# Folding the opening block of a mixture-of-experts and attention kernel into its first feed-forward

## The chip, the cores and the metric

The kernel runs on one core of a Trainium2 chip, and the metric is the time of one execution on the device, in microseconds (us). The core has a matrix engine (TensorE, PE in the profile; its weight loads are PEld), a vector engine (VectorE, DVE), a scalar engine (ScalarE, ACT), GpSimd (POOL) and SyncE (SP), which only issues transfers here. Each follows its own instructions in order and waits for the others by semaphores. Transfers between the chip's memory (DRAM) and the on-chip memory (SBUF) are DMAs; SP and ScalarE have a DMA queue each, and 16 DMA engines serve all queues. Matrix products land in eight banks of a memory of their own (PSUM).

## What is computed

2048 rows of 128 values go through a feed-forward, an attention and the same feed-forward again, each behind a layer norm and added to its input. Everything is float32.

```python
x = x + 0.5 * ffn(layernorm(x))
x = x + attn(layernorm(x))
x = x + 0.5 * ffn(layernorm(x))

def ffn(x):                       # 8 experts, each row uses its best one
    pb = softmax(x @ gate_w + gate_b)
    sel = (index of the largest pb) == expert
    for each expert e:
        h = gelu(x @ w1[e] + b1[e])
        out += (pb * sel)[:, e] * (h @ w2[e] + b2[e])
```

The attention projects to q, k and v, runs a short convolution and a chunked delta rule, two FIR filters on v, and mixes the four branches by a small gate network with its own weights (gW1, gW2). The change touches the attention only in that its constants are loaded and prepared during the first feed-forward.

## The kernel before

The 2048 rows are 16 tiles of 128 rows. `moe_ffn` (L48) is one feed-forward; it is called with rep 0 and rep 1. It computes the layer norm (`moments`, L413, then xr at L311), transposes the rows on TensorE (L220), multiplies by the gate's weights (L212), and VectorE works out for each row the best expert and its place `pos` (L355) in a list sorted by expert. That list, `xsort`, lies in DRAM, one for each rep, 23 tiles of 128 rows of 129 values (the last is the row's number), since each expert's part is padded to whole tiles. GpSimd scatters the 16 tiles into it (L196). SP loads the list back in six groups (xs, L172), and 23 tiles go through the experts: TensorE's first product (L256), gelu on ScalarE (L297), TensorE's second product (L272), the bias added on VectorE (Y, L376), and GpSimd scatters each Y tile to `ysort` (L203). VectorE stages each tile's weights ahead of use (`stage`, L363). At the end SP loads the rows in their own order (G, L177) and VectorE adds them to X (L408).

The pads of both lists must lie in DRAM before rows are scattered over them: `pad` (128 x 23 x 129 values, filled by GpSimd) is stored twice, once for each rep, and in rep 0 GpSimd waits for both stores (`pad_zero`, L192) before its first scatter.

In `program` an opening block stands ahead of `moe_ffn` (L1655 to L1697): SP loads X in one DMA and waits for it, ScalarE loads b1 and the gate's weights, stores the pads and copies the transposed b1, GpSimd makes constants and the pad tile, VectorE zeroes five tiles for the attention's gate (`zero`). A block ends when all engines have ended their part; only then does the next one start.

In rep 0 the feed-forward carries work for the attention (`attn_consts`): `load` (SP, forty small DMAs behind W1, W2 and b2), `make_masks` (GpSimd), `products` (TensorE: the gate's statistics weights, and v's projection joined with its convolution) and `finish` (VectorE: what `products` needs and leaves). `products` stands behind the ranks and ahead of the first expert product on TensorE; `finish` stands ahead of the first `stage` on VectorE. The order on each engine is the order of the code.

Of the kernel before, what the change touches and what calls it, by code (L numbers as in the profile page):

```python
# [47 lines left out]
def moe_ffn(nc, rep, cst, mem, banks, NT, NE, F, load=None, make_masks=None, products=None, finish=None):  # L48
# [14 lines left out]
    with ExitStack() as ctx:  # L63
        def sb(name, shape, dt=F32):
            return ctx.enter_context(nc.sbuf_tensor(f"{name}_{rep}", shape, dt))

        def sem(name):
            return ctx.enter_context(nc.semaphore(f"{name}_{rep}"))
# [91 lines left out]
        with nc.Block() as block:  # L160

            @block.sync
            def _(sp):
                sp.dma_start(W1[:], a["L0_ffn_w1"].rearrange("e d f -> d e f")).then_inc(weights_in, 16)
                sp.dma_start(W2[:], a["L0_ffn_w2"].rearrange("e (j f) d -> f e j d", f=P)).then_inc(weights_in, 16)
                sp.dma_start(b2bc[:], a["L0_ffn_b2"].partition_broadcast(P)).then_inc(weights_in, 16)
                if rep == 0:
                    load(sp)

                sp.wait_ge(scattered, 16 * NT)  # L170
                for c, (g, n) in enumerate(groups):
                    sp.dma_start(xs[:, g:g + n, :], xsort[g * P:(g + n) * P, :].rearrange("(t p) d -> p t d", p=P))\  # L172
                      .then_inc(x_loaded[c], 16)

                sp.wait_ge(y_stored, 16 * MAXT)
                for c in range(NC):
                    sp.dma_start(G[:, c * 4:(c + 1) * 4, :], ysort[c * 4 * P:(c + 1) * 4 * P, :].rearrange("(t p) d -> p t d", p=P))\  # L177
                      .then_inc(x_loaded[c], 16)
                if rep == 1:

                    for c in range(NC):
                        sp.wait_ge(x_done, c + 1)
                        sp.dma_start(mem["out"][:, c * 4:(c + 1) * 4, :], X[:, c * 4:(c + 1) * 4, :]).then_inc(mem["stored"], 16)
                    sp.wait_ge(mem["stored"], 16 * NC)

            @block.gpsimd
            def _(gp):
                gp.iota(xr[:, :, D], [[P, NT]], base=0, channel_multiplier=1, allow_small_or_imprecise_dtypes=True).then_inc(numbered, 1)
                if rep == 0:
                    make_masks(gp)  # L190

                    gp.wait_ge(mem["pad_zero"], 32)  # L192
                gp.wait_ge(numbered, 1)
                gp.wait_ge(pos_ready, 1)
                for t in range(NT):
                    gp.indirect_dma_start(xsort, bass.IndirectOffsetOnAxis(pos[:, t:t + 1], 0),  # L196
                                          xr[:, t, :], None).then_inc(scattered, 16)
                for t in range(MAXT):
                    if t % 4 == 0:

                        gp.wait_ge(xT_ready, t // 4 + 1)
                    gp.wait_ge(y_ready, t + 1)
                    gp.indirect_dma_start(ysort, bass.IndirectOffsetOnAxis(row[:, t:t + 1], 0),  # L203
                                          Y[:, t, :], None).then_inc(y_stored, 16)

            @block.tensor
            def _(pe):
# [6 lines left out]

                for t in range(NT):
                    pe.wait_ge(xn_ready, t + 1)
                    if t % 4 == 0 and t >= 8:

                        pe.wait_ge(xnT_ready, t // 4 - 1)
                    tr = pe.transpose(pT[t // 4 % 2][:, t % 4 * P:(t % 4 + 1) * P], xr[:, t, 0:D], ident[:])  # L220
                    if t % 4 == 3:
                        tr.then_inc(xnT_psum, 1)
                        if t > 4:
                            logits(t // 4 - 1)
                logits(NC - 1).then_inc(gate_done, 1)
# [53 lines left out]
                each_tile(pe, tile_products)  # L279

            @block.scalar
            def _(act):
                act.wait_ge(var_ready, 1)
# [5 lines left out]
                act.activation(ex[:], lg[:], ACT.Exp).then_inc(exp_done, 1)  # L289

# [12 lines left out]
            def _(ve):  # L303
                ch = Chain(ve, cst["dve_steps"])

                moments(ve, X, mem, ch, 0 if rep == 0 else NT - 4, NT)
# [14 lines left out]
                ve.wait_ge(gate_done, 1)  # L321
                ch.step(ve.tensor_tensor(lg[:], pR[:, 0:NT * NE].rearrange("p (t e) -> p t e", e=NE),
# [67 lines left out]
                if rep == 0:  # L390
                    finish(ve)
# [21 lines left out]
def moments(ve, X, mem, ch, first, end):  # L413
# [10 lines left out]
def attn_project(nc, cst, mem, banks, B, L, NH):  # L424
# [7 lines left out]
    with ExitStack() as ctx:  # L432
# [36 lines left out]
        with nc.Block() as block:  # L469
# [121 lines left out]
            def _(gp):  # L591
                gp.wait_ge(beta_ready, 1)
# [874 lines left out]
def attn_consts(nc, stack, cst, a, banks, NH):  # L1467
# [93 lines left out]
    def zero(ve):  # L1561
        for z in (wm, wr, wx, wbr, cst["w2bd"]):
            ve.memset(z[:], 0.0).then_inc(zeroed, 1)
# [43 lines left out]
def program(nc, a):  # L1607
# [7 lines left out]
    with ExitStack() as ctx:  # L1615
# [3 lines left out]
        def sem(name):  # L1619
# [26 lines left out]
        x_in, small_in, pad_zero, pool_step, consts, b1_psum, stored = (sem(n) for n in (  # L1646
            "x_in", "small_in", "pad_zero", "pool_step", "consts", "b1_psum", "stored"))
# [7 lines left out]
        with nc.Block() as block:  # L1655
            @block.vector
            def _(ve):
                zero(ve)

            @block.sync  # L1660
            def _(sp):
                sp.dma_start(X[:], x.rearrange("b (n p) d -> p (b n) d", p=P)).then_inc(x_in, 16)
                sp.wait_ge(x_in, 16)

            @block.scalar
            def _(act):
                act.dma_start(b1rows[:], a["L0_ffn_b1"].rearrange("e (j f) -> (e j) f", f=P)).then_inc(small_in, 16)
                act.dma_start(cst["gw"][:], a["L0_ffn_gate_w"]).then_inc(small_in, 16)
                act.dma_start(cst["gb"][:], a["L0_ffn_gate_b"].partition_broadcast(P)).then_inc(small_in, 16)
                act.wait_ge(consts, 3)  # L1670

                for i in range(2):
                    act.dma_start(xsort[i].rearrange("(t p) d -> p t d", p=P), pad[:]).then_inc(pad_zero, 16)
                act.wait_ge(b1_psum, 1)
                act.activation(b1T[:].rearrange("p e j -> p (e j)"), banks[7][:, 0:NE * FC], ACT.Copy)

            @block.gpsimd
            def _(gp):
                gp.memset(cst["ident"][:], 0.0).then_inc(pool_step, 1)
                gp.memset(pad[:], 0.0).then_inc(pool_step, 1)  # L1680
                gp.memset(cst["ones"][:], 1.0).then_inc(pool_step, 1)
                gp.iota(cst["falling"][:], [[-1, NE]], base=NE, channel_multiplier=0, allow_small_or_imprecise_dtypes=True)
                gp.iota(cst["tilestart"][:], [[P, NT]], base=0, channel_multiplier=0, allow_small_or_imprecise_dtypes=True)
                gp.iota(cst["tileno"][:], [[1, MAXT]], base=0, channel_multiplier=0, allow_small_or_imprecise_dtypes=True)
                gp.wait_ge(pool_step, 3)
                gp.affine_select(out=cst["ident"][:], in_=cst["ident"][:], compare_op=ALU.not_equal, fill=1.0,
                                 base=0, pattern=[[-1, P]], channel_multiplier=1).then_inc(consts, 1)
                gp.iota(pad[:, :, D], [[P, MAXT]], base=NT * P, channel_multiplier=1, allow_small_or_imprecise_dtypes=True).then_inc(consts, 1)

                gp.affine_select(out=cst["before"][:], in_=cst["ones"][:], compare_op=ALU.is_gt, fill=0.0,  # L1690
                                 base=0, pattern=[[1, P]], channel_multiplier=-1).then_inc(consts, 1)

            @block.tensor
            def _(pe):
                pe.wait_ge(small_in, 48)
                pe.wait_ge(consts, 3)
                pe.transpose(banks[7][:, 0:NE * FC], b1rows[:], cst["ident"][0:NE * FC, 0:NE * FC]).then_inc(b1_psum, 1)  # L1697

        moe_ffn(nc, 0, cst, mem, banks, NT, NE, F, load, make_masks, products, finish)
        start.close()  # L1700
        with ExitStack() as attn:
# [9 lines left out]
            with ExitStack() as delta:  # L1711
# [6 lines left out]
                attn_project(nc, cst, mem, banks, B, L, NH)  # L1718
# [26 lines left out]
```

## Time and profile before

| | |
|---|---|
| median of 3 runs | 652.96 us (651.89 to 653.84) |
| the profiled execution, first to last instruction | 652.8 us |
| TensorE busy | 447.6 us, 69% |
| VectorE busy | 432.0 us, 66% |
| GpSimd busy | 288.0 us, 44% |
| ScalarE busy | 211.9 us, 32% |
| DMA | 29.79 MB, 32702 packets |

The profile is one execution. A busy share is a mean over stages with different limits, so what a change in one stage is worth has to be read in that stage, from the order of the instructions and from what ended each idle time. In rows of the timeline an arrow in brackets names what the engine waited for last; "SPq" and "ACTq" are the instructions with which SP and ScalarE issue DMAs. A DMA's issue is short; its landing, the time from issue until its semaphore is raised, is shown apart.

### The profile page before, as it was taken

The numbers are of one execution on the slowest core, as the hardware profiler recorded it, in microseconds if no ns is written. First come the engines' busy times: TensorE is split into PE (matmuls) and PEld (weight loads), VectorE is DVE, ScalarE is ACT, GpSimd is POOL, SyncE is SP. The second block draws the span as 40 slices with busy tenths as digits, with TensorE's granted clock in tenths as the row PEclk, the third lists the DMA queues.
The fourth block names the chain that finished last, engine by engine and source line by source line (L and its number), as shares of the span: only waits on it lengthen the run. The fifth ranks groups of instructions, "written<-read, shape, count | busy, mean of one in ns | idle before, by whom it ended". The sixth has DMA issues, their size and how long they took to land. (4 is left out here: it accounts for less than half of the span.)

```text
span 652.8 us, 10786 instructions
## 1 busy us (share of the span) xinstructions
PE 447.6 (69%) x3904; PEld 331.6 (51%) x3905; DVE 432.0 (66%) x925; ACT 211.9 (32%) x436; POOL 288.0 (44%) x219
## 2 busy tenths in 40 slices
PE   0705889279755777766658899999599747009991
PEld 0602889246444566654534455557344436008891
DVE  5432654379648899899989966668917884505543
ACT  1300355244545699111110000002746532004550
POOL 5254144200169999999999600000202310352441
PEclk9999899777975799756665555556898955558997
DMA  9944010200000000000000000000630008123114
GB/s 178 307 128 122 29 38 33 81 2 0 0 2 3 3 4 3 1 1 0 1 1 1 0 1 0 1 1 2 141 70 0 1 1 253 57 59 92 34 33 145
DMA packets 32702, 29.79 MB, mean 46 GB/s; under 512 B 6800, under 2 KB 25776, under 8 KB 32656
## 3 DMA queue, kind: packets, MB, share of 16 engines
q1 hardware_dynamic: 23904, 20.98, 11.6%
q10 hardware_dynamic: 6256, 3.06, 3.0%
q0 software_dynamic: 2496, 5.13, 2.4%
q8 instruction: 30, 0.49, 0.3%
q14 instruction: 16, 0.13, 0.1%
HBM read 16.54 MB, written 9.21 MB: 39 GB/s over the span
## 5 line engine op out<-in xcount | busy, mean ns | idle before, releaser
L966 POOL TENSOR_TENSOR XN<-XN,d_TAP 128x1024 f32<-128x1024 f32 x38 | 91.6, 2410 | 3.0
L297 ACT ACTIVATE hT<-bank,b1s 128x128 f32<-128x128 f32 x184 | 52.1, 372 | 117.2 <-PE bank L256 112.0
L203 POOL DMA_INDIRECT ysort<-Y,row x46 | 44.7, 973 | 74.8 <-DVE Y L376 68.6
L962 POOL TENSOR_TENSOR d_TAP<-VP,firl 128x1024 f32<-128x1024 f32 x38 | 73.8, 1942 | 3.0
L272 PE MATMUL bank<-W,hT 128*128 x368 | 50.7, 281 | 6.0 <-ACT hT L297 5.8
L989 DVE SCALAR_TENSOR_TENSOR FL<-VP,firl,FL 128x256 f32<-128x256 f32 x80 | 54.0, 690 | 0.8
L866 PE MATMUL bank<-d_U,K 32*128 32x128 f32 x128 | 50.7, 497 | 4.8 <-DVE d_U L1054 4.7
L196 POOL DMA_INDIRECT xsort<-xr,pos x32 | 31.3, 979 | 49.1 <-DVE pos L355 39.9
L256 PE MATMUL bank<-xT,w1s 128*128 (+1 forms) x368 | 50.8, 283 | 2.8 <-DVE xT L399 2.8
L272 PEld LDWEIGHTS bank<-W,hT 128*128 128x128 f32 x368 | 45.3, 194 | 8.4 <-issue 8.3
L256 PEld LDWEIGHTS bank<-xT,w1s 128*128 128x128 f32 x368 | 46.4, 198 | 3.7 <-DVE xT L399 3.2
L866 PEld LDWEIGHTS bank<-d_U,K 32*128 32x128 f32 x128 | 31.8, 307 | 29.9 <-DVE d_U L1054 20.7
L1352 POOL TENSOR_TENSOR m_DSQ<-DEL 128x512 f32<-128x512 f32 x4 | 4.1, 1042 | 92.0 <-POOLq L751 89.4
L943 ACT ACTIVATE d_TMP<-bank 128x512 f32<-128x512 f32 x4 | 2.4, 598 | 118.6 <-PE bank L887 118.6
L858 PE MATMUL bank<-d_SB,QT 128*32 128x128 f32 x128 | 40.6, 421 | 0.0
L916 ACT ACTIVATE d_BD<-d_TP 32x512 f32<-32x512 f32 x64 | 40.2, 628 | 0.9
L1017 DVE TENSOR_TENSOR d_BD<-bank,quarter 128x2048 f32<-128x2048 f32 x16 | 36.5, 2288 | 5.8 <-PE bank L744 5.8
L815 PE MATMUL bank<-QT,KT 32*128 32x128 f32 x128 | 27.2, 381 | 19.1 <-DVE d_BD L1033 7.0
L851 PE MATMUL bank<-d_SB,d_WT 128*32 128x128 f32 x128 | 36.1, 421 | 1.6 <-DVE d_U L1024 0.8
L815 PEld LDWEIGHTS bank<-QT,KT 32*128 32x128 f32 x128 | 23.2, 272 | 22.9 <-DVE d_BD L1033 8.7
L989 DVE SCALAR_TENSOR_TENSOR FS<-VP,firs,FS 128x256 f32<-128x256 f32 x16 | 30.3, 1931 | 0.0
L1059 DVE TENSOR_TENSOR d_SB<-bank,blk 128x128 f32<-128x128 f32 x64 | 18.6, 290 | 17.3 <-PE bank L866 16.2
(287 smaller groups left out, 922.6 us busy)
## 6 DMA issues: line engine op xcount, KB each, us to landing
W<-in_L_ffn_w SPq DMA_DIRECT2D x2, 2048.0 KB, 12.9
xsort<-pad ACTq DMA_DIRECT2D x2, 1483.5 KB, 22.0
xs<-xsort SPq DMA_DIRECT2D x10, 258.0 KB, 4.6
G<-ysort SPq DMA_DIRECT2D x8, 256.0 KB, 3.8
b2bc<-in_L_ffn_b SPq DMA_DIRECT2D x2, 512.0 KB, 19.6
m_pairs<-FS SPq DMA_DIRECT2D x4, 256.0 KB, 5.1
m_pairs<-FL SPq DMA_DIRECT2D x4, 256.0 KB, 4.9
m_pairs<-VP SPq DMA_DIRECT2D x4, 256.0 KB, 5.1
```

The lines of the kernel that those rows point to most:

```text
L203: gp.indirect_dma_start(ysort, bass.IndirectOffsetOnAxis(row[:, t:t + 1], 0), Y[:, t, :], None).then_inc(y_stored, 16)
L256: mm = pe.matmul(pH[s % 2][:, j * P:(j + 1) * P], w1s[:, s, j * P:(j + 1) * P], xT[:, bass.ds(t, 1), :], start=True, stop=True)
L272: mm = pe.matmul(pY[s % 2][:, 0:D], hT[:, s % 2, j, :], W2[:, bass.ds(e, 1), j, :], start=(j == 0), stop=(j == FC - 1))
L297: act.activation(hT[:, s % 2, j, :], pH[s % 2][:, j * P:(j + 1) * P], ACT.Gelu, bias=b1s[:, s, j:j + 1]).then_inc(h_ready, 1)
L815: mm = pe.matmul(banks[4 + n % 2][:, t * P:(t + 1) * P], KT[rows, cols], QT[rows, cols], start=True, stop=True)
L858: pe.matmul(o_place(tile)[c * C:(c + 1) * C, :], QT[:, cols], SB[:, b, :], start=(tile % TB == 0), stop=True, skip_group_check=True)
L866: pe.matmul(banks[2 + b][:, 0:P], K[rows, tile, :], U[rows, tile, :], start=(n == 0), stop=(n == STEPS_S - 1), skip_group_check=True).then ...
L916: cp = act.activation(spread_dst(i % 2, a), blocks(TP[a * C:(a + 1) * C, i % NG, :]), ACT.Copy)
L962: gp.tensor_tensor(FLP[:, b, :] if k == 0 else TAP[:], src, coef, ALU.mult).then_inc(pool_fir, 1)
L966: gp.tensor_tensor(FLP[:, b, :], FLP[:, b, :], TAP[:], ALU.add).then_inc(pool_fir, 1)
L989: ve.scalar_tensor_tensor(dst[:, b, part], src, f[:, k:k + 1], dst[:, b, part], ALU.mult, ALU.add).then_inc(fir_step, 1)
L1017: ve.tensor_tensor(BD[:, 2 + i % 2, :, :].rearrange("p s (a n) -> p s a n", n=C), all_blocks(banks[i % 2][:]), mask, ALU.mult).then_inc(z_ ...
```

## The change

The opening block goes. Its parts become functions that `moe_ffn` runs at the head of each engine's work in rep 0, so no barrier stands between them and the feed-forward. X is loaded in four DMAs of four tiles, each with its own semaphore, and `moments` waits for them one by one. SP no longer waits for X. The stores of the pads move from ScalarE's queue to SP's, behind W1 and W2 and ahead of b2 and the attention's loads; SP waits there for the pad tile. The five tiles are zeroed by GpSimd. The transpose of b1 stands on TensorE between the gate's products and the ranks, its copy on ScalarE behind the softmax's exponentials. `products` moves behind the last expert tile on TensorE, where it waits for the last gelu and the last Y, and `finish` moves behind the last Y on VectorE, ahead of the updates of X. The semaphores of the first feed-forward are cleared and freed by GpSimd at the start of the attention.

```diff
@@ moe_ffn
             def _(sp):
+                if rep == 0:
+                    lead["sync"](sp)
                 sp.dma_start(W1[:], ...).then_inc(weights_in, 16)
                 sp.dma_start(W2[:], ...).then_inc(weights_in, 16)
+                if rep == 0:
+                    lead["pads"](sp)
                 sp.dma_start(b2bc[:], ...).then_inc(weights_in, 16)
...
             def _(gp):
+                if rep == 0:
+                    lead["gpsimd"](gp)
...
+                if rep == 0:
+                    lead["tensor"](pe)
                 for t in range(NT):
...
                 logits(NC - 1).then_inc(gate_done, 1)
+                if rep == 0:
+                    lead["turn"](pe)
                 pe.wait_ge(onehot_ready, 1)
...
-                if rep == 0:
-                    products(pe)
...
                 each_tile(pe, tile_products)
+                if rep == 0:
+                    pe.wait_ge(h_ready, FC * MAXT)
+                    pe.wait_ge(y_ready, MAXT)
+                    products(pe)
...
             def _(act):
+                if rep == 0:
+                    lead["scalar"](act)
...
                 act.activation(ex[:], lg[:], ACT.Exp).then_inc(exp_done, 1)
+                if rep == 0:
+                    lead["take"](act)
...
-                moments(ve, X, mem, ch, 0 if rep == 0 else NT - 4, NT)
+                moments(ve, X, mem, ch, 0 if rep == 0 else NT - 4, NT, mem["x_in"] if rep == 0 else None)
...
                 ve.wait_ge(gate_done, 1)
+                if rep == 0:
+                    ve.wait_ge(mem["small_in"], 48)
+                    ve.wait_ge(mem["consts"], 3)
...
                 if rep == 0:
-                    finish(ve)
+                    ve.wait_ge(mem["b1_ready"], 1)
                 for t in range(NB - 1):
                     stage(t, t)
...
                 take_y(MAXT - 1, (MAXT - 1) % NB)
+                if rep == 0:
+                    finish(ve)
                 for t in range(NT):
@@ moments
+        if arrived is not None and n % 4 == 0:
+            ve.wait_ge(arrived[n // 4], 16)
         bs = ve.bn_stats(stats[:, n, :], X[:, n, :])
@@ attn_project
             def _(gp):
+                nc.clear_and_free_semaphores(done)
                 gp.wait_ge(beta_ready, 1)
@@ program
+        def lead_sync(sp):
+            for c in range(4):
+                sp.dma_start(X[:, 4 * c:4 * c + 4, :], x...[:, 4 * c:4 * c + 4, :]).then_inc(x_in[c], 16)
+
+        def lead_scalar(act):
+            act.dma_start(cst["gw"][:], ...).then_inc(small_in, 16)
+            act.dma_start(cst["gb"][:], ...).then_inc(small_in, 16)
+            act.dma_start(b1rows[:], ...).then_inc(small_in, 16)
+
+        def store_pads(sp):
+            sp.wait_ge(consts, 3)
+            for i in range(2):
+                sp.dma_start(xsort[i].rearrange("(t p) d -> p t d", p=P), pad[:]).then_inc(pad_zero, 16)
+
+        def take_b1(act):
+            act.wait_ge(b1_psum, 1)
+            act.activation(b1T[:]..., banks[7][:, 0:NE * FC], ACT.Copy).then_inc(mem["b1_ready"], 1)
+
+        def lead_gpsimd(gp):
...
+            zero(gp)
+
+        def lead_tensor(pe):
+            pe.wait_ge(consts, 3)
+            pe.wait_ge(small_in, 48)
+
+        def turn_b1(pe):
+            pe.transpose(banks[7][:, 0:NE * FC], b1rows[:], ...).then_inc(b1_psum, 1)
```

## Rows read from the trace of the kernel before

**Rows 1.** Timeline of the opening: start us, us, engine, line, work [idle before <-releaser]

```profile
0.87 0.87 SPq L1662 DMA_DIRECT2D X<-in_L_attn_x  x1
...
11.38 3.19 DVE L417 BATCH_NORM_STATS2 stats<-X 128x6 f32<-128x128 f32 x16 [6.13 <-PEq L1655]
...
36.76 0.17 DVE L355 CAST pos<-posf 128x16 int32<-128x16 f32 x1
...
37.82 1.17 POOL L196 DMA_INDIRECT xsort<-xr,pos  x1 [17.05 <-DVE pos L355]
```

**Rows 2.** By line: issue to landing of X; the pads' issues and landings

```profile
DMA to landing us min/median/max: 6.3/6.3/6.3
...
L1673 ACTq DMA_DIRECT2D xsort<-pad x2: 389/2412/4434, 4.7 to 5.1; - x2
...
DMA to landing us min/median/max: 14.0/22.0/30.1
```

**Rows 3.** Windows of both feed-forwards, list load to last Y: busy (instructions), clock, DMA, GB/s

```profile
59.55:119.30 59.75, 50.34 (x400) 47.84 (x398) 30.58 (x112) 25.98 (x92) 21.41 (x22) 0.94 0.17 50
585.40:639.88 54.48, 48.34 (x391) 46.03 (x391) 25.52 (x95) 26.08 (x92) 21.40 (x22) 0.94 0.19 54
```

**Rows 4.** Timeline: the first expert product of each feed-forward

```profile
69.01 1.16 PE L256 MATMUL bank<-xT,w1s 128*128 128x128 f32 x8 [2.78 <-DVE xT L399]
...
590.76 1.83 PE L256 MATMUL bank<-xT,w1s 128*128 128x128 f32 x8
```

**Rows 5.** Timeline: the gate's weight products and what VectorE makes of them

```profile
53.31 3.53 PE L1592 MATMUL bank<-c_wm,blk 128*128 128x512 f32 x4 [20.42 <-DMA wbr<-in_L_attn_gW]
...
63.41 1.12 PE L1601 MATMUL bank<-ident,c_wvs 128*128 128x128 f32 x4 [2.73 <-DVE c_wvs L1583]
...
64.56 0.69 DVE L1586 COPY wvk<-bank 128x512 f32<-128x512 f32 x1 [1.21 <-PE bank L1601]
```

**Rows 6.** Timeline: last Y, load of the gathered rows, updates of X

```profile
119.01 0.29 DVE L376 TENSOR_TENSOR Y<-bank,b2t 128x128 f32<-128x128 f32 x1 [1.29 <-issue]
...
124.59 2.19 DVE L408 SCALAR_TENSOR_TENSOR X<-G,wtok,X 128x128 f32<-128x128 f32 x8 [5.29 <-DMA G<-ysort]
126.98 2.19 DVE L408 SCALAR_TENSOR_TENSOR X<-G,wtok,X 128x128 f32<-128x128 f32 x8 [0.20 <-DMA G<-ysort]
```

**Rows 7.** Queue's packets, MB, share: 4-6, 7-12, 13-18, 22-28 (two), 6.3-18.6 us

```profile
q1 hardware_dynamic: 294, 0.60, 99.3%
...
q10 hardware_dynamic: 2006, 1.04, 124.2%
...
q10 hardware_dynamic: 1281, 0.65, 132.2%
...
q1 hardware_dynamic: 919, 1.85, 79.7%
q10 hardware_dynamic: 919, 0.47, 26.9%
...
q10 hardware_dynamic: 4076, 2.09, 124.9%
```

**Rows 8.** The pads' queue in the windows 30-31 and 34-35 us

```profile
q10 hardware_dynamic: 97, 0.05, 16.5%
...
q10 hardware_dynamic: 6, 0.00, 1.0%
```

**Rows 9.** Timeline: SP's issue of b2 and the last of its small loads

```profile
13.08 18.98 SPq L166 DMA_DIRECT2D b2bc<-in_L_ffn_b  x1
...
51.05 0.43 SPq L1489 DMA_DIRECT2D wbr<-in_L_attn_gW  x1
```

**Rows 10.** Timeline: quicker passes and transposes; window of the experts' end, columns as rows 3

```profile
139.17 7.03 PE L488 MATMUL bank<-XNT,wqkv 128*128 128x512 f32 x16
...
594.90 0.60 PE L244 MATMUL bank<-ident,xs 128*128 128x128 f32 x4
...
111.00:119.30 8.30, 6.73 (x56) 6.17 (x54) 1.63 (x6) 4.46 (x16) 3.88 (x4) 1.00 0.10 34
```

More of the change, by code:

```diff
@@ L45, in step, with moe_ffn @@
         self.wait()
-def moe_ffn(nc, rep, cst, mem, banks, NT, NE, F, load=None, make_masks=None, products=None, finish=None):
+def moe_ffn(nc, rep, cst, mem, banks, NT, NE, F, load=None, make_masks=None, products=None, finish=None, lead=None):
     D = P
@@ L65, in sb @@
             return ctx.enter_context(nc.sbuf_tensor(f"{name}_{rep}", shape, dt))
+        sems = []
         def sem(name):
-            return ctx.enter_context(nc.semaphore(f"{name}_{rep}"))
+            sems.append(nc.alloc_semaphore(name=f"{name}_{rep}"))
+            return sems[-1]
         W1 = sb("W1", [P, NE, F])
@@ L410, in _, with moments @@
                         up_x.then_inc(x_done, 1)
-def moments(ve, X, mem, ch, first, end):
+        return sems
+def moments(ve, X, mem, ch, first, end, arrived=None):
     stats, mv = mem["stats"], mem["mv"]
     for n in range(first, end):
+        if arrived is not None and n % 4 == 0:
+            ve.wait_ge(arrived[n // 4], 16)
         bs = ve.bn_stats(stats[:, n, :], X[:, n, :])
@@ L421, in moments, with attn_project @@
     ch.step(ag)
-def attn_project(nc, cst, mem, banks, B, L, NH):
+def attn_project(nc, cst, mem, banks, B, L, NH, done):
     NT, NG, TB = B * L // P, B * L // BANK, 4
@@ L1559, in make_masks, with zero @@
         gp.tensor_copy(full[:, 1, :], cst["ident"][:]).then_inc(masks, 1)
-    def zero(ve):
+    def zero(gp):
         for z in (wm, wr, wx, wbr, cst["w2bd"]):
-            ve.memset(z[:], 0.0).then_inc(zeroed, 1)
+            gp.memset(z[:], 0.0).then_inc(zeroed, 1)
     def finish(ve):
@@ L1645, in program @@
         mem = {"ST": ST, "ms": ms, "stats": sb("stats", [P, NT, 6]), "mv": sb("mv", [P, NT, 2]), "X": X, "XN": XN, "XNT": XNT, "b1T": b1T, "a": a, "xsort": xsort, "ysort": ysort}
-        x_in, small_in, pad_zero, pool_step, consts, b1_psum, stored = (sem(n) for n in (
-            "x_in", "small_in", "pad_zero", "pool_step", "consts", "b1_psum", "stored"))
+        small_in, pad_zero, pool_step, consts, b1_psum, stored = (sem(n) for n in (
+            "small_in", "pad_zero", "pool_step", "consts", "b1_psum", "stored"))
+        x_in = [sem(f"x_in{c}") for c in range(4)]
         start = ctx.enter_context(ExitStack())
@@ L1654, in program @@
         mem["stored"], mem["out"] = stored, out.rearrange("b (n p) d -> p (b n) d", p=P)
[L1655 to L1697, printed above, removed]
@@ L1699, in program @@
-        moe_ffn(nc, 0, cst, mem, banks, NT, NE, F, load, make_masks, products, finish)
+        mem["x_in"], mem["small_in"], mem["consts"], mem["b1_ready"] = x_in, small_in, consts, sem("b1_ready")
+        def lead_sync(sp):
+            for c in range(4):
+                sp.dma_start(X[:, 4 * c:4 * c + 4, :], x.rearrange("b (n p) d -> p (b n) d", p=P)[:, 4 * c:4 * c + 4, :]).then_inc(x_in[c], 16)
+        def lead_scalar(act):
+            act.dma_start(cst["gw"][:], a["L0_ffn_gate_w"]).then_inc(small_in, 16)
+            act.dma_start(cst["gb"][:], a["L0_ffn_gate_b"].partition_broadcast(P)).then_inc(small_in, 16)
+            act.dma_start(b1rows[:], a["L0_ffn_b1"].rearrange("e (j f) -> (e j) f", f=P)).then_inc(small_in, 16)
@@ new lines, in store_pads @@
+        def store_pads(sp):
[4 more added lines that the diff above has]
+            act.wait_ge(b1_psum, 1)
+            act.activation(b1T[:].rearrange("p e j -> p (e j)"), banks[7][:, 0:NE * FC], ACT.Copy).then_inc(mem["b1_ready"], 1)
+        def lead_gpsimd(gp):
+            gp.memset(cst["ident"][:], 0.0).then_inc(pool_step, 1)
+            gp.memset(pad[:], 0.0).then_inc(pool_step, 1)
+            gp.memset(cst["ones"][:], 1.0).then_inc(pool_step, 1)
+            gp.iota(cst["falling"][:], [[-1, NE]], base=NE, channel_multiplier=0, allow_small_or_imprecise_dtypes=True)
+            gp.iota(cst["tilestart"][:], [[P, NT]], base=0, channel_multiplier=0, allow_small_or_imprecise_dtypes=True)
+            gp.iota(cst["tileno"][:], [[1, MAXT]], base=0, channel_multiplier=0, allow_small_or_imprecise_dtypes=True)
+            gp.wait_ge(pool_step, 3)
+            gp.affine_select(out=cst["ident"][:], in_=cst["ident"][:], compare_op=ALU.not_equal, fill=1.0,
+                             base=0, pattern=[[-1, P]], channel_multiplier=1).then_inc(consts, 1)
+            gp.iota(pad[:, :, D], [[P, MAXT]], base=NT * P, channel_multiplier=1, allow_small_or_imprecise_dtypes=True).then_inc(consts, 1)
+            gp.affine_select(out=cst["before"][:], in_=cst["ones"][:], compare_op=ALU.is_gt, fill=0.0,
+                             base=0, pattern=[[1, P]], channel_multiplier=-1).then_inc(consts, 1)
+            zero(gp)
@@ new lines, in lead_tensor @@
+        def lead_tensor(pe):
+            pe.wait_ge(consts, 3)
+            pe.wait_ge(small_in, 48)
+        def turn_b1(pe):
+            pe.transpose(banks[7][:, 0:NE * FC], b1rows[:], cst["ident"][0:NE * FC, 0:NE * FC]).then_inc(b1_psum, 1)
+        lead = {"sync": lead_sync, "scalar": lead_scalar, "gpsimd": lead_gpsimd, "tensor": lead_tensor, "turn": turn_b1, "take": take_b1,
+                "pads": store_pads}
+        done = moe_ffn(nc, 0, cst, mem, banks, NT, NE, F, load, make_masks, products, finish, lead)
@@ L1717, in program @@
                     db(name, [P, NT, P])
-                attn_project(nc, cst, mem, banks, B, L, NH)
+                attn_project(nc, cst, mem, banks, B, L, NH, done)
                 attn_delta(nc, cst, mem, banks, B, L, NH)
```

## The prediction

> **What bounds the kernel now.** I read the profile in four steps: the queue and engine timeline of the first 70 us (who starts when, and what its idle time waited for), the landing times of the DMAs, the DMA queues' packets in short stretches, and then the two feed-forwards side by side, because the second one runs the same code without the constants and so shows what the first would do without them. No engine is full over the whole span; the change touches only the first 130 us, and there three chains are in series.
>
> The *opening*: X lands 6.3 us after its issue at 0.87, so at 7.2 [rows 1, 2], but the first statistics start at 11.38, when the opening block has closed. 25.4 us later, at 36.76, pos is written and ends at 36.93; GpSimd's first scatter runs at 37.82 and its 17.05 us of idle ended with pos [rows 1]. GpSimd also waits there for both pad stores. They are issued at 4.7 and 5.1, and the second lands 30.1 us after its issue, at about 35.2 [rows 1, 2]: already only 1.7 us before pos. The reader should see here that two chains of nearly equal length meet at the scatter, and that the DMA queues, not an engine, own the second.
>
> The *middle*: from the first load of the sorted rows to the last Y the first feed-forward takes 59.75 us, the second 54.48 [rows 3]; its first expert matmul comes 9.5 us after that load against 5.4 us [rows 3, 4]. What lies between is `products` on TensorE and `finish` on VectorE, from 53.31 to 65.25 [rows 5], ahead of the weight staging on VectorE.
>
> The *tail*: the last Y ends at 119.30, and the X updates start at 124.59, when the gathered rows have landed [rows 6].
>
> **The change, part by part.** The sum is made against the profiled execution, 652.8 us long, 0.1 below the median of the runs.
>
> *Opening block folded, X in parts.* The four groups of statistics can follow the four parts; the last part lands about when the whole did (same bytes, same queue), 7.2, and a quarter of the 3.19 us of statistics follows: they end near 8.0 instead of 14.57 [rows 1, 2]. The rest of the chain is unchanged, so pos comes at about 30.4 instead of 36.93. That is 6.5 us, if nothing else holds the scatter. The transpose of b1 and its copy move between the gate products and the ranks, where TensorE and ScalarE sit idle; nothing is charged, and it would cost a microsecond at most if that cover were gone. The zeroing goes to GpSimd, ahead of its masks; GpSimd waits 17.05 us for pos now [rows 1], so four or five microseconds there are hidden. Clearing the semaphores falls on GpSimd in the attention, where its next work waits for other engines: nothing.
>
> *Pads from SP.* This is the step that decides. Before, the pads' queue (q10, ScalarE's) started as soon as X was in; W1 and W2 on SP's queue (q1) came behind. Now X, W1, W2, the pads and b2 stand on one queue in that order, so the pads start when the weights are through. X's packets end at about 6.3, where the pads' queue takes the engines over. The weights are 4.19 MB, 2048 packets of 2 KB; q1 alone carries 294 such packets in 2 us [rows 7], 147 per us, so they take 13.9 us and end at 20.2. The pads are 2 x 128 x 23 = 5888 packets of 516 bytes. Alone on the engines they ran at 401 per us between 7 and 12 us, at 256 per us between 13 and 18, and 4076 of them took the 12.3 us from 6.3 to 18.6 [rows 7]. I take that course again: 12.3 us, then the other 1812 at 256 per us, 7.1 us, so the mean engine ends at 39.6. The engines don't end together: 97 packets of the pads' queue still run between 30 and 31 us and 6 between 34 and 35 [rows 8], a spread of 4 us at a shared pace of some 9 packets per us and engine, so about 20 of an engine's 368 packets on either side of the mean; at 16 per us and engine that is 1.3 us. Half a microsecond lies between the last packet and the landing (34.7 to 35.2). The pads land at 41.4, the scatter starts 0.9 us later as it did after pos, at 42.3: +4.5 us against 37.82, and all of the 6.5 us that pos gains is waited away. The bounds: all pads at 401 per us (14.7 us, a spread of 0.8), landing at 36.2 and a scatter at 37.1 (-0.7); all at 256 per us (23.0 us), landing at 45.0 and a scatter at 45.9 (+8.1). I stay between the ends because the slow pace set in after 3000 packets in the one stretch that shows the pads alone.
>
> The price of one queue is visible: with both queues at work 919 packets of each ran in 6 us [rows 7], so q1 lost nothing of its pace and q10 rode along. The Trainium skill, page "DMA: Bandwidth & Descriptors", section "Rules for kernel authors", says that spreading DMAs over issuing engines doesn't help bandwidth, since all run on the same 16 DMA engines; by it the order is all that changes, and the pads would end when the whole pile ended before, at 35.2. The trace disagrees with it in the stretch above, as far as one stretch goes.
>
> Behind the pads SP still has b2 and forty small loads, the last of them issued at 51.05 before; b2's own issue lasted 18.98 us, to 32.06, since SP's queue was full [rows 9]. If b2 is now taken only when the pads are nearly in, at 36 to 41 us, the loads end at 55 to 60, and SP's next step, the load of the sorted rows, comes 21.7 us after the scatter's start, at 64: hidden, with 4 us to spare.
>
> *Products and finish behind the experts.* In the middle the first feed-forward becomes what the second is: 54.48 instead of 59.75, -5.3 us (-4.1 if only the way to the first matmul shortens) [rows 3, 4]. In the tail they come back. TensorE may start when the last Y is out, 119.3; VectorE must end `finish` before the first X update. The chain lasted 11.94 us (53.31 to 65.25) [rows 5]. Its first four passes took 0.88 us each; sixteen passes of the same width took 7.03 us in the projections, 0.44 each, and the four transposes took 1.12 against 0.60 [rows 5, 10]. The clock granted in the experts' last 8 us is 1.00, the upper level, 2.4 GHz [rows 10], so I take the quick pace: 11.94 - 1.8 - 0.5 = 9.6 us, and X updates from 129.0 instead of 124.59. The gap of 0.2 us between their two halves closes: +4.2 us. At the slow pace it is +6.5. The cover there is the 5.3 us of waiting for the gathered rows, and the chain is nearly twice that long.
>
> Sum: +4.5 - 5.3 + 4.2 = +3.4, so 652.8 + 3.4 = 656.2 us.
>
> **The rivals.** *Pads in time.* If the transfers' sum decides and not the queue, the pads land at 35.2, the scatter starts at 36.1 (-1.7), and the sum is -1.7 - 5.3 + 4.2 = -2.8: 650.0. At the pace of 401 per us the pads land at 36.2, and it is -0.7 - 1.1 = -1.8: 651.0. For it speaks that a pad packet beside a weight packet took little of an engine's time (26.9% of the share against 79.7% [rows 7]); against it that alone, as it will be now, it took more. This is the outcome that the rule of the Trainium skill named above (page "DMA: Bandwidth & Descriptors", "Rules for kernel authors") would give. The point from which it decides: the other two steps leave -1.1, so pads landing before 38.0 make the kernel no slower.
>
> *The whole gain.* If the pads land before 30.4, pos alone sets the scatter, at 31.3: -6.5 - 1.1 = -7.6, 645.2. They would have to run in some 10 us, near 590 per us, half as fast again as in the best stretch; only a store that starts ahead of the weights would do that.
>
> *Both dear ends.* Pads at 256 per us and the products at the slow pace: +8.1 - 4.1 + 6.5 = +10.5, 663.3. For it speaks that the first passes of the products did run at the slow pace before, and that the slow pace of the pads was steady for 5 us.
>
> **How the numbers follow.** The forecast has a chance of 0.61, with a range of its own from 653.5 to 660; pads in time 0.23; the whole gain 0.05; both dear ends 0.11. A measurement here tells 0.3%, 2 us, from no change. The forecast gives 0.52 to slower and 0.09 to the same, pads in time 0.13 to faster and 0.10 to the same, the whole gain goes to faster and the dear ends to slower: faster 0.18, same 0.19, slower 0.63. The range from 649.6 to 661 leaves out the whole gain, half of the dear ends and a little of the edges, under 0.2.
>
> **What would show it.** In the profile after: statistics starting near 4 us and pos near 30; GpSimd's first scatter later than 37.8, its idle time ended by the pads' DMA and not by pos; q1 with 2 KB packets alone until about 20 us and then 516-byte packets alone; the pads' issue on SP long, as b2's was. The load of the sorted rows to the first expert matmul should take 5.4 us, to the last Y 54.5. X updates should start after `finish` and not after the gathered rows, some 9.6 us behind the last Y. Wrong it is if the pads land before 38, if pos ends the scatter's wait, or if the X updates wait for DMA.

## The result

The changed kernel takes 656.47 us against 652.35 us, each the median of 20 runs: a ratio of 1.0061, with an interval of 1.0048 to 1.0074. In a second measurement it was 657.36 against 652.74, 1.0068 (1.0040 to 1.0096). It is slower by about 4 us. All runs of these two measurements are in the fast state; single executions profiled later stand alone, so their state can't be told.

One thing about the scale comes first. Each run's time stands some 1.75 us above its span: the profiled execution of the changed kernel spans 653.5 us and took 655.26, a later one of the kernel before spans 652.2 and took 653.95. So the profile that the prediction rests on, 652.8 us, belongs to an execution of about 654.6 us and not to the median, and the two first profiles (652.8 and 653.5) show less of a difference than the runs do.

The timeline of the changed kernel's opening and middle; columns as in [rows 1]:

```profile
3.95 0.87 DVE L445 BATCH_NORM_STATS2 stats<-X 128x6 f32<-128x128 f32 x4 [3.81 <-DMA X<-in_L_attn_x]
...
6.22 15.93 SPq L1700 DMA_DIRECT2D xsort<-pad  x2
...
31.55 0.18 DVE L377 CAST pos<-posf 128x16 int32<-128x16 f32 x1
...
40.37 1.17 POOL L205 DMA_INDIRECT xsort<-xr,pos  x1 [22.98 <-DMA xsort<-pad]
...
62.35 3.22 SPq L179 DMA_DIRECT2D xs<-xsort  x6
...
67.38 2.08 PE L266 MATMUL bank<-xT,w1s 128*128 128x128 f32 x8
```

The pads' issues and landings, by line:

```profile
L1700 SPq DMA_DIRECT2D xsort<-pad x2: 5658/7941/10224, 6.2 to 16.5; - x2
...
DMA to landing us min/median/max: 23.6/23.9/24.3
```

Beside [rows 1]: the statistics start 7.4 us earlier, pos ends at 31.73 instead of 36.93, and the first scatter runs 2.6 us later. What ended its wait is no longer pos but the pads' DMA: pos lies ready for 8.6 us. The second store was issued at 16.5 and landed at 40.1 (16.5 + 23.6), 0.3 us ahead of the scatter. SP sits 15.9 us in the issue of the two pad stores.

The packets of SP's queue in the changed kernel, windows 8-10, 10-12, 14-16, 20-22, 28-30 and 34-36 us (packets, MB, share):

```profile
q1 hardware_dynamic: 383, 0.78, 102.9%
...
q1 hardware_dynamic: 402, 0.80, 105.8%
...
q1 hardware_dynamic: 282, 0.58, 105.1%
...
q1 hardware_dynamic: 824, 0.43, 122.4%
...
q1 hardware_dynamic: 644, 0.33, 117.0%
...
q1 hardware_dynamic: 400, 0.21, 136.9%
```

The first three are weights (2 KB a packet), the other three pads. One queue now does in turn what two did beside each other in [rows 7]: the weights at 191 to 201 packets per us between 8 and 12 us and at 141 later, until about 19, then the pads at 412, 322 and at last 200 per us. Between 20 and 36 us this core moves some 0.2 MB per us or less.

The tail, timeline:

```profile
117.14 0.29 DVE L398 TENSOR_TENSOR Y<-bank,b2t 128x128 f32<-128x128 f32 x1 [1.29 <-issue]
...
117.54 1.96 PE L1622 MATMUL bank<-c_wm,blk 128*128 128x512 f32 x4 [0.43 <-issue]
...
123.36 1.29 DVE L1610 SCALAR_TENSOR_TENSOR wbr<-bank,wbr 128x512 f32<-128x512 f32 x2 [4.65 <-PE bank L1628]
...
127.21 0.69 DVE L1616 COPY wvk<-bank 128x512 f32<-128x512 f32 x1 [1.21 <-PE bank L1631]
127.82 4.28 DVE L432 SCALAR_TENSOR_TENSOR X<-G,wtok,X 128x128 f32<-128x128 f32 x16
```

Beside [rows 6]: 10.4 us lie between the last Y and the first update of X, where 5.3 lay, and no update waits for the gathered rows any more; they follow VectorE's own `finish`.

### The profile page after: what moved, and what is told of

The parts are those of the page before. It is cut to its first block and busy times, and to the rows that moved or that the text cites. A ratio compares the mean times of both kernels' runs of the same rounds, so it can differ in the third digit from the quotient of the medians.

```text
span 653.5 us, 10779 instructions
## 1 busy us (share of the span) xinstructions
PE 440.5 (67%) x3904; PEld 325.9 (50%) x3905; DVE 428.0 (65%) x920; ACT 210.5 (32%) x435; POOL 292.1 (45%) x224
## 5 line engine op out<-in xcount | busy, mean ns | idle before, releaser
L254 PE MATMUL bank<-ident,xs 128*128 128x128 f32 x46 | 8.9, 338 | 67.4 <-DMA xs<-xsort 67.4
L254 PEld LDWEIGHTS bank<-ident,xs 128*128 128x128 f32 x46 | 7.0, 176 | 68.1 <-issue 68.0
L845 PE MATMUL bank<-QT,KT 32*128 32x128 f32 x128 | 24.9, 357 | 22.7 <-DVE d_BD L1063 10.4
L420 DVE CAST row<-xs 128x4 int32<-128x4 f32 (+1 forms) x12 | 2.0, 170 | 51.5 <-PE bank L254 51.3
```

## The experiments

Three theories are told apart. *The queue*: the pads come late because they stand behind W1 and W2 on one queue, and their landing sets the scatter. *The sum*: 16 engines serve all queues, so the queue is indifferent. *The tail*: the loss lies in the products behind the experts alone. Each kernel is the changed one with the edit shown; ratios are to the kernel before, run beside it.

### Pads on ScalarE's queue

```diff
-                if rep == 0:
-                    lead["pads"](sp)
                 sp.dma_start(b2bc[:], ...).then_inc(weights_in, 16)
@@ lead_scalar
+            act.wait_ge(consts, 3)
+            for i in range(2):
+                act.dma_start(xsort[i]..., pad[:]).then_inc(pad_zero, 16)
```

> The changed kernel with one step undone: both pad stores are issued by ScalarE again, on its own queue, as soon as the pad tile is ready; all else stays (no opening block, X in four parts, products behind the experts). Theory of the queue (the pads come late because they stand behind W1 and W2 on one queue): weights and pads run side by side from about 7 us, some 150 packets of each per us until the weights are through near 21, then the remaining 3800 pads alone, 12 to 15 us: they land at 35 to 38, the first scatter moves from 40.4 to 36 to 38.5, and the kernel takes 652 to 654.5. Theory of the sum (16 engines serve all queues, so the queue is indifferent): the pads land where they did, near 40, and the time stays at 656.5. Theory of the tail (the loss lies in the products behind the experts alone): the scatter may move, the time stays within 1 us of 656.5.

Measured: 655.79 us, 1.0040 (1.0020 to 1.0060). Timeline, the by-line landings of the pads, and both queues' packets between 12 and 17 us:

```profile
4.71 13.23 ACTq L1696 DMA_DIRECT2D xsort<-pad  x2
...
17.96 1.28 ACT L299 ACT_TABLE_LOAD   x1 [17.96 <-issue]
...
39.77 0.17 DVE L375 CAST pos<-posf 128x16 int32<-128x16 f32 x1
...
40.83 1.17 POOL L203 DMA_INDIRECT xsort<-xr,pos  x1 [23.60 <-DVE pos L375]
...
L1696 ACTq DMA_DIRECT2D xsort<-pad x2: 401/6600/12798, 4.7 to 5.1; - x2
...
DMA to landing us min/median/max: 22.5/27.7/32.9
...
q1 hardware_dynamic: 760, 1.52, 80.3%
q10 hardware_dynamic: 758, 0.39, 26.5%
```

The two queues do run side by side, 152 packets of each per us, and the pads land at 38.0 (5.1 + 32.9), at the late end of what the queue's theory expected. The time doesn't show it: the expected 652 to 654.5 was missed, and so was the first scatter (40.8 instead of 36 to 38.5), which pos set this time. ScalarE stood 13.23 us in the issue of the stores (4.85 before, when the weights came later), its square root for the layer norm had to wait behind, and pos came at 39.9. This run supports the overlap and doesn't test what it is worth; its landing lies only 0.3 us ahead of the earliest of the changed kernel's four (38.3 to 41.1, further down), so it parts the queue's theory from the sum's by the packets and not by the landing. It does show that with the block folded the stores can't simply stay on ScalarE's queue.

### Pads ahead of the weights, still on SP

```diff
                     lead["sync"](sp)
+                    lead["pads"](sp)
                 sp.dma_start(W1[:], ...)
                 sp.dma_start(W2[:], ...)
-                if rep == 0:
-                    lead["pads"](sp)
```

> The changed kernel with the two pad stores ahead of W1 and W2 on SP, on the same single queue. Theory of the queue: the pads start near 7 us, take 19.4 us at the course seen before and land near 28, before pos (31.7), so pos sets the first scatter at 32.5 instead of 40.4; the weights and b2 land at 42 to 44, which nobody needs before 54. Then SP's small loads are late: they can only be issued from about 38 on, end near 58, and hold the load of the sorted rows to 58 instead of 62.4, so the kernel gains some 4.3 us, 652; if the loads end by 54 it gains 8, 648.5. Theory of the tail: the scatter may move, the time stays within 1 us of 656.5.

Measured: 649.05 us, 0.9938 (0.9916 to 0.9960). Timeline:

```profile
4.70 4.99 SPq L1699 DMA_DIRECT2D xsort<-pad  x2
...
24.05 12.55 SPq L172 DMA_DIRECT2D b2bc<-in_L_ffn_b  x1
...
32.25 1.17 POOL L204 DMA_INDIRECT xsort<-xr,pos  x1 [15.01 <-DVE pos L376]
...
55.62 0.43 SPq L1518 DMA_DIRECT2D wbr<-in_L_attn_gW  x1
56.09 3.32 SPq L178 DMA_DIRECT2D xs<-xsort  x6
```

The landings of the pads, by line:

```profile
L1699 SPq DMA_DIRECT2D xsort<-pad x2: 367/2475/4583, 4.7 to 5.1; - x2
...
DMA to landing us min/median/max: 13.1/18.0/23.0
```

The second pad store landed 23.0 us after its issue at 5.1, at 28.1, where 28 was expected. X's packets end near 6.1, so the pads alone took 22.0 us; the prediction's course for them gives 21.2 to the landing. pos sets the scatter. What is late next is what was expected: the last small load is issued at 55.62, and the load of the sorted rows follows at once at 56.09, 23.8 us behind the scatter instead of 21.8. Same queue, other order, 1.2% less than the changed kernel, both taken against the kernel before: the order on the queue holds the scatter, and the tail's theory alone is out.

### Products and finish back in front

```diff
                 pe.matmul(pTot[:, 0:NT * NE], ones[:], onehot[:], ...).then_inc(ranks_done, 1)
+                if rep == 0:
+                    pe.wait_ge(mem["b1_ready"], 1)
+                    products(pe)
...
                 each_tile(pe, tile_products)
-                if rep == 0:
-                    pe.wait_ge(h_ready, FC * MAXT)
-                    pe.wait_ge(y_ready, MAXT)
-                    products(pe)
...
                     ve.wait_ge(mem["b1_ready"], 1)
+                    finish(ve)
                 for t in range(NB - 1):
                     stage(t, t)
...
-                if rep == 0:
-                    finish(ve)
                 for t in range(NT):
```

> The changed kernel with products and finish back in their old places (after the ranks on TensorE, with a wait for the copy of b1 that the same PSUM bank needs; ahead of the first staging on VectorE); pads stay on SP. The products can start when the last small load has landed, near 54.5, while the scatter runs, and finish ends near 66.5; three stagings follow, so the first expert product comes at about 70 instead of 67.4 (+2.8). The X updates start when the gathered rows land, 5.3 us behind the last Y instead of 10.4 (-4.8 with the gap between the halves). By the prediction's sum the two places are worth about the same, here -2.0: 654.5. Theory of the tail: the whole loss of 4 us goes, 652.5 or less.

Measured: 655.55 us, 1.0041 (1.0015 to 1.0066). Timeline:

```profile
66.77 0.69 DVE L1613 COPY wvk<-bank 128x512 f32<-128x512 f32 x1 [0.75 <-PE bank L1628]
...
70.09 0.42 DVE L392 COPY w1s<-W 128x512 f32 x1
...
71.23 2.08 PE L269 MATMUL bank<-xT,w1s 128*128 128x128 f32 x8 [3.37 <-DVE xT L420]
```

The first expert product came 3.9 us later than in the changed kernel (expected 2.8), the tail was 10.0 us instead of 14.7, and the X updates ended at 132.2 against 132.1. The two places are worth the same to within what the runs tell, and most of the loss stays (1.0041, with 1.0061 and 1.0068 for the changed kernel), so the tail's theory, 652.5 or less, is out once more.

### The second pad store late

```diff
@@ store_pads
-            for i in range(2):
-                sp.dma_start(xsort[i]..., pad[:]).then_inc(pad_zero, 16)
+            sp.dma_start(xsort[0]..., pad[:]).then_inc(pad_zero, 16)
@@ moe_ffn, SP, behind the loads of the sorted rows
+                if rep == 0:
+                    sp.dma_start(xsort[1]..., pad[:]).then_inc(pad_late, 16)
@@ moe_ffn, GpSimd
-                    gp.wait_ge(mem["pad_zero"], 32)
+                    gp.wait_ge(mem["pad_zero"], 16)
...
+                if rep == 0:                # behind the last scatter of Y
+                    gp.wait_ge(mem["pad_late"], 16)
```

> The changed kernel with only the first feed-forward's pad store ahead of its scatter; the store for the second feed-forward's list goes out from SP behind the loads of the sorted rows, and GpSimd waits for it at the end of the first feed-forward. Theory of the queue: 2944 packets instead of 5888 stand behind the weights, from 18.7 on, 8.6 us at the pace of the changed kernel's own trace; they land near 29, before pos at 31.7, and the scatter starts at 32.5 instead of 40.4. The loads are through by 45 to 50, the load of the sorted rows follows the scatter at 54.4, and the kernel takes 648.6. Theory of the sum: the same. Theory of the tail: no more than 1 us.

Measured: 647.15 us, 0.9913 (0.9880 to 0.9945). Timeline:

```profile
6.08 10.54 SPq L1704 DMA_DIRECT2D xsort<-pad  x1
...
32.60 1.17 POOL L207 DMA_INDIRECT xsort<-xr,pos  x1 [15.22 <-DVE pos L381]
...
54.26 3.15 SPq L179 DMA_DIRECT2D xs<-xsort  x6
```

The landing of the one store, by line, and the queue's packets between 20 and 22 and between 24 and 26 us:

```profile
L1704 SPq DMA_DIRECT2D xsort<-pad x1: 10543/10543/10543, 6.1 to 6.1; - x1
...
DMA to landing us min/median/max: 25.5/25.5/25.5
...
q1 hardware_dynamic: 767, 0.40, 123.4%
...
q1 hardware_dynamic: 400, 0.21, 128.7%
```

Half of the packets behind the weights, and pos sets the scatter at 32.6, where 32.5 was expected. But it is a near thing: the store landed at 31.6 (6.1 + 25.5) and not near 29, 0.1 us ahead of pos. The pace of the changed kernel's own trace, on which the 29 rests, didn't hold. Between 24 and 26 us the pads ran at 200 per us, where the changed kernel's ran at 326. The pace of 200 sets in after some 1900 of the pads' packets here and after some 4700 in the changed kernel, so it isn't a matter of a count sent, such as the prediction's 3000; what sets it is not shown. The second list's pads aren't needed for another 500 us.

### Both kernels again

> The changed kernel once more, for a second profile and beside the experiments on one chip. Theory of the queue: the pads again land between 38 and 43 and set the first scatter, pos (31.7) waits; from the last Y to the end of the X updates 14.7 us. The ratio to the kernel before 1.004 to 1.008. If the pads' landing moves by 2 us or more between the two profiles, the wider spread of this kernel's times (652.9 to 659.5) has a cause in it; if it moves by less than 0.5, not.

> The kernel before once more, for a second profile: how far do its parts move from one execution to the next. The X updates of the first feed-forward ended at 129.2 and 523.6 us followed; in the changed kernel and four variants 520.5 to 521.7 followed. If the rest is again above 523, something in the change shortens it; if it is between 520 and 522.5, the rest moves by itself from execution to execution.

> One more profile of the changed kernel, to place the part of the loss that two pairs of profiles leave open: the times differ by 4.1 to 4.6 us, the ends of the first feed-forward by 2.9 and 1.0 us (132.1 against 129.2, 131.7 against 130.7), and the rest of the execution took 521.4 to 523.9 in either kernel. If the loss lies in the first feed-forward alone, its end in further profiles is 132 to 134 here and 129 to 130 in the kernel before, and the rest is the same. If part of it lies behind, the rest is longer here by 1 to 2 us.

> The same for the kernel before: end of the first feed-forward at 129 to 130 if the loss lies there alone; the rest 522 to 523, as in the changed kernel.

> As the third profile of the changed kernel: end of the first feed-forward 132 to 134, pads landing 40 to 42, the rest as in the kernel before.

> As the third profile of the kernel before: end of the first feed-forward 129 to 130, first scatter at 37.8 to 38.0 and ended by pos.

With the first two there are four profiles of each kernel. The parts, in us, with the difference of the means:

| part | before | changed | difference |
|---|---|---|---|
| first scatter at | 37.82, 37.96, 37.73, 37.83 | 40.37, 41.38, 39.05, 38.58 | +2.0 |
| to the load of the sorted rows | 21.7, 21.6, 21.6, 21.6 | 22.0, 21.7, 21.8, 21.6 | +0.2 |
| to the last Y | 59.75, 61.08, 59.05, 58.26 | 55.08, 54.41, 54.73, 55.11 | -4.7 |
| to the end of the X updates | 9.87, 10.07, 10.04, 9.99 | 14.67, 14.20, 14.66, 14.51 | +4.5 |
| rest | 523.6, 521.5, 520.3, 521.0 | 521.4, 523.9, 521.1, 521.6 | +0.4 |
| span | 652.8, 652.2, 648.7, 648.7 | 653.5, 655.6, 651.3, 651.4 | +2.4 |

First scatters of the changed kernel (second and fourth profile), timeline:

```profile
41.38 1.17 POOL L205 DMA_INDIRECT xsort<-xr,pos  x1 [24.15 <-DMA xsort<-pad]
```

```profile
38.58 1.17 POOL L205 DMA_INDIRECT xsort<-xr,pos  x1 [21.23 <-DMA xsort<-pad]
```

In the kernel before, the scatter starts within 0.23 us of the same moment, since an engine's chain sets it; in the changed kernel it moves over 2.8 us with the pads' landing (38.3 to 41.1), and the load of the sorted rows with it (60.2 to 63.1). Between the first two profiles the landing moved by 1.0 us, between the two marks that were set for it, so that alone decided nothing; over four it is one source of this kernel's wider spread (652.9 to 659.5), and how much of the spread it makes is not shown. The rest moves by 3 us from execution to execution in either kernel, and its means are 0.4 apart: no sign that the change touches it. The expectation that further profiles of the changed kernel end their first feed-forward at 132 to 134 was wrong, they ended at 130.3 and 129.8, and those of the kernel before at 128.4 and 127.7, not at 129 to 130. The fourth landing, 38.3, missed its 40 to 42. Four profiles of each place 2.4 us; the timed rounds say 4.1 and 4.6. With single executions moving this much, where the remaining 2 us lie stays open.

### Finish behind the stagings

```diff
@@ as "Products and finish back in front", but
                 for t in range(NB - 1):
                     stage(t, t)
+                if rep == 0:
+                    finish(ve)
                 def take_group(c):
```

> The changed kernel with products back after the ranks on TensorE, and finish on VectorE behind the first three stagings instead of ahead of them; pads stay. Theory: products on their old place cost only what stands behind them on VectorE. finish ends at 67.5 as in the experiment with both in front, but no staging follows, so the first expert product comes at 68.3 (67.4 in the changed kernel, 71.2 with finish ahead of the stagings), and the tail has its 10.0 us again instead of 14.7: -3.7 against the changed kernel, 652.8. Rival (the products themselves delay the experts, by the clock or by TensorE's order): the first expert product comes at 70 or later, and the time stays near 655.5.

Measured: 652.37 us, 1.0000 (0.9975 to 1.0024). Timeline:

```profile
67.96 0.69 DVE L1614 COPY wvk<-bank 128x512 f32<-128x512 f32 x1 [1.21 <-PE bank L1629]
...
69.63 1.16 PE L269 MATMUL bank<-xT,w1s 128*128 128x128 f32 x8
```

The first expert product starts 2.3 us later than in the changed kernel, 1.3 later than expected, and still the last Y is 0.8 us earlier (116.64). Against the run with `finish` ahead of the stagings, where nothing else differs, the way from the list's load to the last Y is 53.8 us instead of 59.9. Of these 6.0 us, 2.1 lie ahead of the first expert product and 2.7 in the four tiles that follow. TensorE's passes show the latter: windows (columns as in [rows 3]) of the run with `finish` ahead, then of this one:

```profile
69.00:71.00 2.00, 0.00 (x0) 0.00 (x0) 1.69 (x7) 0.00 (x0) 0.00 (x0) 0.50 0.07 21
71.00:75.00 4.00, 3.77 (x17) 3.77 (x18) 1.65 (x6) 1.14 (x4) 0.00 (x0) 0.50 0.00 0
...
67.00:69.00 2.00, 2.00 (x11) 2.00 (x11) 0.88 (x3) 0.00 (x0) 0.00 (x0) 0.50 1.10 292
71.00:75.00 4.00, 4.00 (x36) 3.82 (x34) 2.55 (x10) 2.40 (x10) 0.00 (x0) 1.00 0.01 4
```

With the stagings still to come TensorE stands idle for 3.4 us ahead of the first expert product, and then does its first tiles at a granted clock of 0.50, the lower level, 1.2 GHz (the first eight passes take 2.08 us). Here it goes over without a break from the last products to the transposes and the first expert product, and the clock is back at the upper level, 1.00, from 70 us on (1.16 us). In the changed kernel, after 38 us of idle, the first eight passes took 2.08 us as well, though its row reads 1.00 there, so the row alone doesn't settle the pace of that stretch. So the products in front cost next to nothing; what was dear was the three stagings that stood behind `finish` on VectorE, with the idle time and the slow passes that they brought. The times differ less than the profiles, 652.37 and 655.55 (this profile is of a run 2.4 us below its median).

### Both waits gone

The late second pad store and `finish` behind the stagings, together.

> The second pad store late (as in the experiment of that name) and products in front with finish behind the first stagings. Theory of the queue: pos sets the scatter at 32.6, the sorted rows are loaded from 54.3 on; the small loads are through near 46, so products run from 46 to 58 beside the scatter and finish ends near 58, when the first rows have been transposed: first expert product at 59.2 to 59.7, last Y near 108, X updates ended 10 us later at 118 instead of 132.1: -14, 642.5. Rival (what products take from the stretch of the scatter comes back in the experts' start): 647, as without this move.

Measured: 643.23 us, 0.9859 (0.9827 to 0.9891). Timeline:

```profile
46.32 3.75 PE L1624 MATMUL bank<-c_wm,blk 128*128 128x512 f32 x4 [18.66 <-DMA wbr<-in_L_attn_gW]
...
59.37 0.69 DVE L1618 COPY wvk<-bank 128x512 f32<-128x512 f32 x1 [1.21 <-PE bank L1633]
...
61.04 1.32 PE L273 MATMUL bank<-xT,w1s 128*128 128x128 f32 x8
```

The products run from 46.3 beside the scatter. The first expert product comes at 61.0, later than the 59.2 to 59.7 expected, yet the last Y comes at 107.48 (107.50 with the products behind), and the X updates end at 117.6, as expected (118). This version is faster than both kernels, by 1.4% than the one before: the folded block is worth its gain once neither the pads nor the products stand in its way.

## Why the prediction was right, and where it was off

**The change as a whole.** Forecast +3.4 us; the runs say +4.1, four profiles of each +2.4. The step that decided was named rightly: the pads behind the weights on one queue hold the scatter, and the earlier pos is waited away, in all four profiles of the changed kernel. The loss is still a balance of steps and not the price of one: it goes when the pads are out of the way (0.9938, 0.9913), and also when they stay and the products come back in front with `finish` behind the stagings (1.0000). Two things that the forecast's closeness hides: the frame was wrong (the profile's 652.8 us was taken for the median's execution, and it is a span, 1.75 us short of the time), and the single terms were off by more than the sum: +3.4 was forecast for them, and as measured below they come to +1.8. That 656.2 lies 0.3 us from the median is luck.

**Opening block and X in parts.** pos was forecast for 30.4 and came at 31.6 on the mean. The last statistics ended at 8.6 and not 8.0, and the layer norm's 16 steps on VectorE took 4.96 us in the changed kernel's profile (4.45 before). Nothing hung on it.

**Pads from SP, +4.5 forecast, +2.0 measured (0.8 to 3.6).** The mechanism was right, its size off by a factor of two: the scatter was forecast for 42.3 and came at 39.8 on the mean. Three terms were mis-sized, all to the same side. The weights, priced at 147 packets per us from X's stretch, ran at 191 to 201 between 8 and 12 us and only later at 141, and were through at about 19 instead of 20.2 (1.2 us). The pads then took 21 us in the first profile (forecast 21.2) and 19 to 22 over the four, 20.5 on the mean (0.7 us): the course taken from the kernel before held in sum, but not as it was explained, by a count of 3000 packets. And the 0.9 us from the landing to the scatter was taken from the scatter's start after pos; behind the pads it was 0.3 (0.6 us). The bounds (-0.7 to +8.1) hold all four. The load of the sorted rows was not held by the small loads, as forecast: the last of them was issued at 52.6, it came at 62.4.

The rule of the Trainium skill that spoke against this step ("DMA: Bandwidth & Descriptors", "Rules for kernel authors": no bandwidth from spreading DMAs over issuing engines) would have had the pads land at 35.2 and the kernel at 650.0. They landed at 38.3 to 41.1 (0.3 us ahead of the four first scatters). On the second queue, beside the same weights and the small loads, they landed at 38.0. Here the trace and the rule differ, by what two queues carry at once, but not everywhere: between 12 and 17 us both queues together moved 1.91 MB where the one queue with the weights moved 1.48 (729 packets), while between 10 and 12 us that one queue moved 0.80 MB, as much as both together (0.78). The gain shows against the pads alone, 0.10 to 0.21 MB per us. Whether it needs two queues, or only loads and stores in flight together, no run here tells; how much of it the kernel could use, the run with the pads on ScalarE's queue leaves open.

**Products behind the experts, -5.3 + 4.2 forecast, -4.7 + 4.5 measured.** Both terms held to 0.6 us, and the experiment with both in front found the exchange to be worth nothing either way within its noise. The quick pace that was assumed for the products in the tail was nearly there: 1.96 us for the first four passes, 1.76 assumed, 3.53 before. What the working didn't see is why the old place cost 5.3 us: not the products themselves, but the order on VectorE, with the stagings behind `finish`. With the stagings first, the list's load to the last Y took 53.8 us with the products in front, less than the 54.4 to 55.1 with the products gone.

**The rivals.** *Pads in time* failed at its own point, a landing before 38.0, though the earliest profile missed it by only 0.3 us. *The whole gain* came in part where pos was let to set the scatter: 4.2 and 6.1 us less than the kernel before (649.05 and 647.15), 7.6 forecast. Its word that only a store ahead of the weights would do that was wrong: half the pads behind the weights did it too, by 0.1 us. *Both dear ends* didn't come: neither pace was at its end.

## What to carry to other kernels

When a store moves to another queue, read what stands ahead of it there: its landing comes behind everything in front, and whoever waits for it inherits the spread of the transfers too. Before a step is moved off a path, look at what is queued behind it on its engine; putting the waiting step behind those few instructions gave more here (1.0000) than moving the work to a place that has its own path (1.0061). A gain at the start of a chain is only worth what the next releaser leaves of it, so list the second-latest releaser of each join before counting.

## What was not expected of the hardware

An issue is not always short, and it can hold its engine while other transfers run: ScalarE's two pad stores took 4.85 us to issue before the weights were queued and 13.23 us beside them, SP's 15.93 us behind them. Stores of 516-byte rows that run alone are slower at their end than at their start (412, 322, 200 packets per us in the changed kernel; 384 and 200 with one store). Beside 2 KB loads of another queue 152 per us cost the loads little: the weights were through some 1 us later than with the queue to themselves (20.2 and 19.0, reckoned from the packets in both traces).
